# Cross-attention on one core: the row maxima reach the score banks by ScalarE, the max sweep runs beside the scores

## The edit

The product of ones and `negrow` is no longer part of each chunk. Once in a phase TensorE spreads the negative maxima over a 1024-column tile, ScalarE copies that to `seed` in SBUF, and then writes it into each `st` tile before the chunk's products, which add to it. Sweeps leave the `st` tiles after the first eight and run in a tile `pair` (two of the three banks `aux`), one before and one after the two score chunks of a group, with a third in each of the first five groups. The third bank is `single`. The denominators are copied out of PSUM by ScalarE, their reciprocal is taken in four parts, and the multiplication by it and the low part of the heads go from VectorE to Pool. The output projection comes two phases after its scores instead of one. Pool's split of the value weights stays first in a phase. The diff, cut to its core:

```diff
...
-AHEAD = SWEEPS + 2
+FIRST = SWEEPS
+EXTRA = 5
...
+def sweeps_of(gg):
+    return [FIRST + 3 * gg + i for i in range(3)] if gg < EXTRA else [2 * gg + FIRST + EXTRA + i for i in range(2)]
+def spread_group(n):
+    return None if n + 1 == PHASES else 3 if n == 0 else 2
+def turn_group(n):
+    return None if n + 1 == PHASES else 3 if n == 0 else 1
...
-        aux = [pb(f"aux{i}") for i in range(RING)]
+        pair = pb("pair", 1024)
+        single = pb("single")
         def st_bank(i, head):
             return st[i][:, head * 512:(head + 1) * 512]
         def bank(key):
-            return aux[USE[key] % RING]
+            at = PLACE[key]
+            return single if at == SINGLE else pair[:, at[0] * 512:(at[-1] + 1) * 512]
+        def sweep_banks(s):
+            return st[s % 2] if s < FIRST else pair
...
+            def normalise(n):
+                eng.wait_ge(heads_kept, n + 1)
+                eng.wait_ge(recip_done, QT * (n + 1))
+                eng.tensor_tensor(o_norm[:, :], o_raw[:, :], den[:, :], ALU.mult).then_inc(norm_done, 1)
+            def heads_lo(n):
+                eng.wait_ge(o_hi, n + 1)
+                eng.tensor_tensor(o_part[1][:, :], o_norm[:, :], o_part[0][:, :].bitcast(F32),
+                                  ALU.subtract).then_inc(o_lo, 1)
...
                     eng.wait_ge(aux_done, USE["v", n // 2, QT - 1] + 1)
                     split_wv(n // 2 + 1)
                 add_chunk(n, 1)
-                if n:
-                    if n >= 2:
-                        eng.wait_ge(aux_done, USE["out", n - 2, 1] + 1)
-                    split_wo(n - 1)
+                if n >= 2:
+                    heads_lo(n - 2)
+                    if n >= 3:
+                        eng.wait_ge(aux_done, USE["out", n - 3, 1] + 1)
+                    split_wo(n - 2)
                 add_chunk(n, 2)
                 add_chunk(n, 3)
-                if n == 2:
-                    start_y(1)
                 if n + 3 < PHASES:
                     eng.wait_ge(aux_done, USE["k", n + 1, 1] + 1)
                     split_wqk(n + 3)
-                for kt in range(4, KT):
-                    add_chunk(n, kt)
-                if n == PAIRS + 1:
+                if n == 2:
+                    start_y(1)
+                add_chunk(n, 4)
+                add_chunk(n, 5)
+                add_chunk(n, 6)
+                if n:
+                    normalise(n - 1)
+                add_chunk(n, 7)
+                if n == PAIRS + 2:
                     deviation(0)
+            eng.wait_ge(aux_done, USE["out", PHASES - 3, 1] + 1)
+            split_wo(PHASES - 2)
+            heads_lo(PHASES - 2)
             eng.wait_ge(aux_done, USE["out", PHASES - 2, 1] + 1)
             split_wo(PHASES - 1)
+            normalise(PHASES - 1)
+            heads_lo(PHASES - 1)
             deviation(1)
...
             def take(key):
-                if USE[key] >= RING:
-                    eng.wait_ge(*emptied(ORDER[USE[key] - RING]))
+                for other in BEFORE[key]:
+                    eng.wait_ge(*emptied(other))
                 return bank(key)
...
-                if s >= AHEAD:
-                    eng.wait_ge(exp_done, s - AHEAD + 1)
+                half, qt = divmod(i, QT)
+                if qt == 0:
+                    eng.wait_ge(qk_hi, 3 * n + 2 + half)
+                if s >= FIRST:
+                    take(("sweep", s))
                 elif s >= 2:
                     eng.wait_ge(piece_done, s - 1)
                 qh, kh = q[n % 3][0], k[n % 3][0]
+                to = sweep_banks(s)
...
+            def spread_max(n):
+                to = take(("seed", n))
+                eng.wait_ge(negrow_done, n + 1)
+                for head in range(2):
+                    last = nc.tensor.matmul(to[:, head * 512:(head + 1) * 512], half_ones[head][:, :],
+                                            negrow[:, :, :].rearrange("p t c -> p (t c)"), start=True, stop=True)
+                last.then_inc(aux_done, 1)
             def scores(c):
                 n, kt = divmod(c, KT)
                 if kt == 0:
                     eng.wait_ge(qk_lo, 3 * n + 3)
-                if c + AHEAD - 2 < SWEEPS * PHASES:
-                    eng.wait_ge(piece_done, c + AHEAD - 1)
-                else:
-                    eng.wait_ge(exp_done, c - 1)
+                eng.wait_ge(seeded, c + 1)
                 (qh, ql), (kh, kl) = q[n % 3], k[n % 3]
                 keys = slice(kt * P, (kt + 1) * P)
-                for i, (left, right) in enumerate(((kh, qh), (kl, qh), (kh, ql))):
+                for left, right in ((kh, qh), (kl, qh), (kh, ql)):
                     for head in range(2):
                         rows = slice(head * DH, (head + 1) * DH)
-                        nc.tensor.matmul(st_bank(c % 2, head), left[rows, keys], right[rows, :],
-                                         start=(i == 0), stop=False)
-                if kt == 0:
-                    eng.wait_ge(negrow_done, n + 1)
-                for head in range(2):
-                    rows = slice(head * DH, (head + 1) * DH)
-                    last = nc.tensor.matmul(st_bank(c % 2, head), ones_r[rows, :],
-                                            negrow[n % 2][rows, :, :].rearrange("p t c -> p (t c)"),
-                                            start=False, stop=True)
+                        last = nc.tensor.matmul(st_bank(c % 2, head), left[rows, keys], right[rows, :],
+                                                start=False, stop=left is kh and right is ql, skip_group_check=True)
                 last.then_inc(st_done, 1)
...
             max_rows(0)
-            sweep(8)
-            sweep(9)
-            eng.wait_ge(ones_set, 2)
+            eng.wait_ge(ones_set, 3)
+            spread_max(0)
             for n in range(PHASES):
                 for g in range(BLOCKS):
                     c = KT * n + 2 * g
+                    sweeps = sweeps_of(BLOCKS * n + g)
+                    sweep(sweeps[0])
                     scores(c)
                     scores(c + 1)
+                    sweep(sweeps[1])
                     if g == 0 and prepares(n):
                         project_q(n + 2)
                         project_k(n + 2, 0)
-                    if g == 1 and prepares(n):
+                    if g in (1, 3) and values_of(n):
+                        project_v(values_of(n), 2 * (n % 2) + g // 2)
+                    if g == 2 and prepares(n):
                         project_k(n + 2, 1)
-                    if g in (1, 2) and values_of(n):
-                        project_v(values_of(n), 2 * (n % 2) + g - 1)
-                    if g == 2 and turns_second(n):
+                    if g == turn_group(n):
+                        max_rows(n + 1)
+                    if g == 1 and n >= 2:
+                        project_out(n - 2, 0)
+                        project_out(n - 2, 1)
+                    if g == spread_group(n):
+                        spread_max(n + 1)
+                    if g == 3 and turns_second(n):
                         turn(1, 2 * (n - 1))
-                    if g == 3:
-                        if n:
-                            project_out(n - 1, 0)
-                            project_out(n - 1, 1)
-                        if n + 1 < PHASES:
-                            max_rows(n + 1)
-                        if turns_second(n):
-                            turn(1, 2 * (n - 1) + 1)
-                    sweep(c + AHEAD)
-                    sweep(c + AHEAD + 1)
+                        turn(1, 2 * (n - 1) + 1)
                     times_v(c)
                     times_v(c + 1)
                     if g == 0 and n:
                         denominators(n - 1)
+                    for s in sweeps[2:]:
+                        sweep(s)
+            project_out(PHASES - 2, 0)
+            project_out(PHASES - 2, 1)
             denominators(PHASES - 1)
             project_out(PHASES - 1, 0)
             project_out(PHASES - 1, 1)
...
+            def keep_denominators(n):
+                eng.wait_ge(aux_done, USE["den", n] + 1)
+                if n:
+                    eng.wait_ge(norm_done, n)
+                nc.scalar.activation(den[:, :], bank(("den", n))[:, :], ACT.Copy).then_inc(den_kept, 1)
             def heads_hi(n):
                 eng.wait_ge(norm_done, n + 1)
-                nc.scalar.activation(o_part[0][:, :], bank(("den", n))[:, :], ACT.Copy).then_inc(o_hi, 1)
+                nc.scalar.activation(o_part[0][:, :], o_norm[:, :], ACT.Copy).then_inc(o_hi, 1)
...
+            def keep_seed(n):
+                eng.wait_ge(aux_done, USE["seed", n] + 1)
+                nc.scalar.activation(seed[n % 2][:, :, :], pair[:, :].rearrange("p (h q) -> p h q", h=2),
+                                     ACT.Copy).then_inc(seed_kept, 1)
+            def seed_scores(c):
+                n, kt = divmod(c, KT)
+                if n >= PHASES:
+                    return
```

(189 more changed lines are left out.)

95 lines of the change are left out of this document (24 added, 71 removed).

## What the kernel has to compute

```python
qh = (q @ W_qs).reshape(B, Lq, N_HEAD, K_DIM)
kh = (k @ W_ks).reshape(B, k.shape[1], N_HEAD, K_DIM)
vh = (v @ W_vs).reshape(B, v.shape[1], N_HEAD, V_DIM)
attn = jnp.einsum('bqhd,bkhd->bhqk', qh, kh) / temperature
attn = jax.nn.softmax(attn, axis=-1)
out = jnp.einsum('bhqk,bkhd->bqhd', attn, vh).reshape(B, Lq, N_HEAD * V_DIM)
out = out @ fc_w + fc_b
x = out + residual
# then a layer norm of x over its last axis, scaled by ln_g and shifted by ln_b
```

## The kernel as it stood

| | before |
|---|---|
| median of 3 runs | 507.67 us (506.11 to 508.15) |
| profiled execution, its own time | 506.96 us |
| its span in the profile | 505.1 us |
| mean granted TensorE clock | 0.982 |
| TensorE busy | 473.1 us (94%) |
| VectorE busy | 316.6 us (63%) |
| ScalarE busy | 201.9 us (40%) |
| Pool busy | 337.6 us (67%) |
| TensorE's share of the chain that ended last | 88% |

### One profiled run, no edit

The page is one execution under the profiler, slowest core; times in us unless marked ns, Lnnn a source line. Parts: engine busy times, 40 slices in busy tenths (PEclk is TensorE's granted clock), DMA queues, the critical chain, the costliest instruction groups (busy, mean ns, idle before and its releaser), DMA issues.

```text
span 505.1 us, 6935 instructions
## 1 busy us (share of the span) xinstructions
PE 473.1 (94%) x2784; PEld 280.2 (55%) x2784; DVE 316.6 (63%) x335; ACT 201.9 (40%) x253; POOL 337.6 (67%) x207
## 2 busy tenths in 40 slices
PE   4989999999999999999999989999999999989932
PEld 4755566566556656655655656555565665534412
DVE  3665475666856566585756657576766668675345
ACT  3333444354344434434434344443443443444410
POOL 4516757696675867867586866878488765767951
PEclk9999999999999999999999999999999999999975
DMA  8400010000100000000100001000100000000101
GB/s 280 133 4 1 21 32 21 13 22 0 32 21 12 22 25 28 1 10 22 32 22 12 21 1 34 19 10 22 32 21 12 1 1 12 1 12 0 53 0 42
DMA packets 14799, 13.41 MB, mean 27 GB/s; under 512 B 1072, under 2 KB 13744, under 8 KB 14768
## 3 DMA queue, kind: packets, MB, share of 16 engines
q1 hardware_dynamic: 14768, 12.98, 8.1%
HBM read 11.93 MB, written 1.05 MB: 26 GB/s over the span
## 4 chain that ended last, share of the span: by engine, by line
PE 88%; DVE 4%; POOL 3%; ACT 2%; DMA 1%; issue 1%; POOLq 0%; SPq 0%; DVEq 0%; ACTq 0%
PE heads L438 22%; PE st L418 19%; PE aux L353 14%; PE aux L377 10%; PE st L396 8%; PE st L424 5%; PE aux L459 5%; POOL ksum L279 3%; PE aux L447 3%; ACT probs L564 2%; PE aux L344 1%; DMA y<-in_x 1%; DVE piece L641 1%; DVE aux L662 1%; DVE stats L688 1%
## 5 line engine op out<-in xcount | busy, mean ns | idle before, releaser
L279 POOL TENSOR_TENSOR ksum<-ksum,probs 128x1024 f32<-128x1024 f32 x96 | 228.4, 2379 | 96.8 <-ACT probs L564 89.6
L564 ACT ACTIVATE probs<-st 128x1024 f32<-128x1024 f32 x128 | 127.1, 1027 | 174.8 <-PE st L424 174.3
L641 DVE TENSOR_REDUCE piece<-st 128x2 f32<-128x1024 f32 x128 | 150.9, 1220 | 57.5 <-PE st L396 57.5
L438 PE MATMUL heads<-probs,v 128*64 128x512 f32 x512 | 124.1, 605 | 0.8 <-ACT probs L564 0.8
L438 PEld LDWEIGHTS heads<-probs,v 128*64 128x64 f32 x512 | 30.8, 136 | 61.2 <-issue 57.6
L279 POOL TENSOR_TENSOR ksum<-probs 128x1024 f32<-128x1024 f32 x16 | 38.2, 2391 | 38.5 <-ACT probs L564 38.5
L418 PE MATMUL st<-q_hi,k_hi 64*128 64x512 f32 x256 | 59.2, 456 | 3.5 <-DVE piece L641 3.1
L662 DVE RECIPROCAL aux<-aux 128x512 f32<-128x512 f32 x16 | 53.9, 3367 | 13.2 <-PE aux L447 13.0
L418 PEld LDWEIGHTS st<-q_hi,k_hi 64*128 64x128 f32 x256 | 24.5, 183 | 62.4 <-DVE piece L641 41.2
L396 PE MATMUL st<-k_hi,q_hi 64*128 64x512 f32 x256 | 49.6, 453 | 3.5 <-ACT probs L564 2.2
L418 PE MATMUL st<-q_lo,k_hi 64*128 64x512 f32 x256 | 51.5, 391 | 0.0
(11 more groups left out here) (69 smaller groups left out, 605.7 us busy)
## 6 DMA issues: line engine op xcount, KB each, us to landing
wqk_raw<-in_L_xattn_W_qs SPq DMA_DIRECT2D x16, 128.0 KB, 2.1
wqk_raw<-in_L_xattn_W_ks SPq DMA_DIRECT2D x16, 128.0 KB, 2.3
ctx_raw<-in_ctx SPq DMA_DIRECT2D x4, 512.0 KB, 7.1
wv_raw<-in_L_xattn_W_vs SPq DMA_DIRECT2D x8, 256.0 KB, 3.2
wo_raw<-in_L_xattn_fc_w SPq DMA_DIRECT2D x16, 128.0 KB, 2.0
y<-in_x SPq DMA_DIRECT2D x2, 512.0 KB, 5.7
out<-y SPq DMA_DIRECT2D x2, 512.0 KB, 2.8
fcb_row<-in_L_xattn_fc_b SPq DMA_DIRECT2D x1, 128.0 KB, 6.9
```

The source lines that it names most:

```text
L279: eng.tensor_tensor(ksum[n % 2][:, :, :], left[:, :, :], probs[c % 4][:, :, :], ALU.add).then_inc(ksum_done, 1)
L438: last = nc.tensor.matmul(heads[head * DH:(head + 1) * DH, :], v[n // 2 % 2][:, kt, at:at + DH], probs[c % 4][:, head, :], start=(kt == 0) ...
L564: nc.scalar.activation(probs[c % 4][:, :, :], st[c % 2][:, :].rearrange("p (h q) -> p h q", h=2), ACT.Exp).then_inc(exp_done, 1)
L641: nc.vector.tensor_reduce(piece[n % 2][:, half, :, qt], st[s % 2][:, :].rearrange("p (h k) -> p h k", h=2), AX.X, ALU.max, negate=True).th ...
```

## Expected

TensorE was taken to bound the kernel from the first scores to the last phase. Terms of -22 + 7 + 14 + 4 + 8 - 4 gave +7 us; a third off 21 us of waits gave about 507.7, predicted as 508.5 us, 495 to 521.

## Measured

New time over old: 1.0101, so slower.

The changed kernel takes 512.41 us (median of 5 runs, 512.03 to 513.1) against 508.08 us (5 runs, 506.11 to 508.49) for the kernel before: a ratio of 1.0101, with a 95% interval of 1.0084 to 1.0117. It is slower, by 4.3 us between the medians; the medians alone have a ratio of 1.0085, the lower edge of that interval. The profiled execution spans 510.5 us, against 505.1 us.

The account below looks back on a forecast made before the run.

Parts of the forecast that it names:

- The work taken off TensorE, 22 us: Whole run: dropping the maxima's product gives 29.4 us, two spread matmuls in each of 16 phases cost 7.4 us.
- the 29.4 us that the sum had for all 128 chunks: Score chunks on TensorE: a pair of maxima's-product matmuls takes 0.23 us of the chain, 29.4 us over 128 chunks.
- Waits in the steady phases, 1 us each, 14 us in all: TensorE waits at second sweeps, the output projection's second half and ScalarE's seed work: about 1 us a phase, 14 us.
- The largest item, 0.5 us for ScalarE's copy and writes of the seed: Steady phase: ScalarE keeps the seed, then writes two tiles at 1.03 us each, against 1.87 us of value products: 0.5 us.
- The third sweeps, 7 us: First five groups: another sweep follows the third at once and waits for VectorE's reduction, about 1.5 us each, 7 us.
- The start, 2 us, and the end of phase 0, as much: Spreading, keeping and writing the seed before any scores costs 2 us, and as much at the first phase's end.
- The end, 8 us: Run's end: normalisation, low part, weight split and postponed projection ahead of the denominators join Pool's additions on the chain: 8 us.
- Phase 14, 4 us back: Phase 14, where sweeps waited for exponentials in the kernel before: about 4 us gained.
- the work taken off phases 14 and 15, 2.8 us: Last two phases: their part of the 22 us fall in TensorE's work, which was counted over all 16 phases.
- a third of the 21 us for steady waits and extra sweeps: Steady phases and extra sweeps: a third of their 21 us taken off, since waits in a row partly absorb each other.
- The way to the other side that was named, about 497 us: Small waits fall under TensorE's work; only start, end and half the extra sweeps remain: about 497 us; faster had chance 0.40.

## Looking back

### Why the prediction came out as it did

The forecast was 508.5 us, 495 to 521, with slower a little likelier than faster. Measured were 512.41 us against 508.08, 4.3 us slower. The forecast was a sum of terms, +7 us, from which 7 us were then deducted. The time lies in the range, but partly by luck, since errors of several us cancel in the sum.

**The work taken off TensorE, 22 us: right mechanism, too large.** TensorE bounds a steady phase, and its work counts there nearly in full: with the maxima's product left out of the kernel before, which also drops the subtraction, a steady phase fell by 1.69 of the 1.84 us removed. The whole kernel fell from 507.78 to 484.39 us, by 23.4 us and not by the 29.4 us that the sum had for all 128 chunks, because phase 0 gave nothing and the last two phases with the end 1.2 us. The spread that the change puts in the product's place costs 0.48 us a phase on the chain, for the 0.46 estimated.

**Waits in the steady phases, 1 us each, 14 us in all: mis-sized.** From phase 5 on a phase became about 0.98 us shorter where the work taken off is 1.38 us by the forecast's terms (1.84 less 0.46), so 0.4 us were lost. Only 0.1 us of that is idle time of TensorE (27.66 of 27.76 us busy, before 28.73 of 28.73). The rest lies in its own products and isn't traced to one of them; the sweeps take 3.4 us of the chain, now that they run in pairs, instead of 2.7. The largest item, 0.5 us for ScalarE's copy and writes of the seed, didn't show: with all 128 writes left out, though not the copy, a phase from 5 on took the same 27.75 us, and the whole kernel only 3.2 us less. In phases 1 to 4 TensorE waits 2.4 us for the low part of the transposed inputs, which the forecast didn't have.

**The third sweeps, 7 us: right.** Each of the first five groups has a third sweep (the coarse product for the maxima) with another right behind it in the same tile. TensorE waited 7.0 us for VectorE's reductions, nearly all behind these sweeps. With the third sweep moved between two value products that fell to 1.7 us and the kernel to 508.85 us, 3.6 us less than as changed.

**The start, 2 us, and the end of phase 0, as much: the first right, the second half as large, and one effect left out.** The first scores begin 2.0 us later, and at the end of phase 0 TensorE waits 0.9 us for the masked maxima. The prediction missed that TensorE, nearly idle from 31.6 to 34.7 us, came back at the lower clock, granted 0.56: the first two chunks took 2.77 us instead of 1.4.

**The end, 8 us: right mechanism, somewhat larger.** After the last value product the kernel needs 31.4 us instead of 21.9. The postponed output projection and Pool's work for it stand ahead of the last denominators, 5.2 us; denominators at the lower clock 0.6, their copy 0.65, and multiplication and low part on Pool with what joins them 1.2; and Pool's last addition itself ends 1.8 us later behind the last value product, mostly for a multiplication of 1.3 us put before it. With the denominators put first, alone, the kernel took 508.17 us, 4.2 us less than as changed. The Trainium skill, "GPSIMD Engine Reference", section "Performance versus the Vector engine", gives 1.96 times VectorE's time for a two-input addition on Pool; the traces agree roughly, 1.28 against 0.70 us, or 1.8 times.

**Phase 14, 4 us back, and the work taken off phases 14 and 15, 2.8 us: they gave 1.2 us together.** Phase 14 became 1.3 us shorter and phase 15 none. Pool's additions were on the chain there before (32% of it from 440 to 484 us) and are more so now (43% from 440 to 479 us). ScalarE's copy of the heads waits 1.3 us for Pool's multiplication at the start of phase 15, and TensorE 2.0 us for the exponential behind it. That Pool holds these two phases is read from the chain; no run tests it.

**The weakest steps** are thus that gain of 6.8 us in the last two phases, which came as 1.2, and the steady waits. By the forecast's terms phases 1 to 13 would have become about 3.5 us faster (17.9 us of work less 13 us of waits and one extra sweep); they became 11.2 us faster. Of these 11.2 us, 1.6 are phase 9's, where the layer norm's statistics left the chain, which the forecast didn't have either. These two errors, 7.7 us one way and 5.6 the other, leave the sum of +7 us near the measured +4.3, and that is luck. The forecast then took off a third of the 21 us for steady waits and extra sweeps, because "waits in a row partly absorb each other". In size that corrected the steady waits, but the gain missing at the end then stood alone, and the result is 4.7 us above the 507.7 that the sum gave. No run shows the reason given for the deduction.

The way to the other side that was named, about 497 us, had the small waits vanish. That came close to true in the steady phases, where TensorE idles 0.1 us. But it also had the full 22 us and 4 us of gains and 15.5 us for start, end and half the extra sweeps, where the two ends took 17.8 us net of what was saved in them.

**The main cause of the outcome** is the serial work and waits added at the two ends: 8.3 us up to the end of phase 0 and 9.5 us after the last value product, against 12.4 us gained between them. Tests account for 7.9 of these 17.8 us: with the third sweeps moved, the last denominators put first, and the last phase's multiplication and low part on VectorE again, the kernel took 504.48 us, 0.7% faster than the kernel before, with the steady phases left as they were. The lower clock at the start and the rest of the ends are read from the traces alone.

### What to carry to other kernels

When work is taken off the bounding engine in every repetition, cost the first and the last repetition apart: at the start here nothing ran beside the new steps, and each added its full duration, and in the last two phases another engine, Pool, was on the chain, so that the gain didn't come. After postponing a step by a stage, look at the end of its engine's queue: the drained step should stand behind, not ahead of, whatever starts the last chain. New work on an idle engine can be nearly free if its results are wanted later than it can deliver them: 128 us of it, left out here, gave 3.2 us.

### What the hardware showed beyond what was expected

After the idle time at the start, the length of the spell at the lower clock differed between kernels that are the same there. Three stretches of the kernel with the last denominators put first (columns as above):

```profile
...
34.00:37.00 3.00, 1.82 (x8) 1.24 (x10) 1.23 (x1) 2.74 (x3) 0.00 (x0) 0.56 0.00 0
37.00:40.00 3.00, 3.00 (x14) 2.06 (x11) 0.63 (x1) 2.05 (x2) 0.00 (x0) 0.50 0.00 0
40.00:43.00 3.00, 3.00 (x12) 2.19 (x10) 1.14 (x2) 1.17 (x2) 2.38 (x1) 0.80 0.00 0
...
```

It came to full clock only within the third stretch, where its mean is 0.80; the changed kernel had a mean of 0.64, 0.79 and 1.00 in the same three. The copy of phase 0's heads came 1.35 us later with the denominators first than in the changed kernel, although the two programs differ only at the end. So a difference of about a microsecond between two single profiles of such kernels needs no cause in the program. The Trainium skill, "TensorE: Matmul & The Clock Gate", section "Part 1: The HAM clock gate", says that the throttled state is the default, that activity releases it, and that the number of slow matmuls varies from run to run. The traces agree with the last two: the clock came back from 0.50 to 0.80 and 1.00 while TensorE worked, after different times. They don't show the first; in the changed kernel's first 5 us, before any matmul, the clock column reads 1.00.
